# Nine DMAs a batch for the attention's operands, the loads of the maxima issued first, and one step of the routing moved ahead of a pair of gathers

**Profile.** One profiled execution on the slowest core, in us unless ns is written; L12 is line 12 of the kernel. 1 busy time (PEld: TensorE's weight loads), 2 busy tenths in 40 slices (PEclk: granted clock), 3 DMA queues, 4 the chain that ended last, 5 costly groups with the idle time before them and its releaser, 6 DMA issues.

```text
span 661.1 us, 14606 instructions
## 1 busy us (share of the span) xinstructions
PE 550.3 (83%) x4465; PEld 374.5 (57%) x4465; DVE 417.8 (63%) x1578; ACT 367.4 (56%) x867; POOL 373.7 (57%) x458
## 2 busy tenths in 40 slices
PE   3449999999997687989898979989986999999940
PEld 3338888899894233334343434343434888989940
DVE  6937657334337777789797978969723744444426
ACT  2125445455552267687777767867782555655620
POOL 3777756841323655566878774624243677765650
PEclk9999999999998579799898989989996999999985
DMA  8776647675442211112222221111021475555529
GB/s 278 238 225 208 202 141 233 194 240 180 150 135 71 62 56 56 56 55 59 67 72 67 69 68 56 52 55 42 19 82 54 141 225 190 177 166 178 161 63 358
DMA packets 66155, 86.02 MB, mean 130 GB/s; under 512 B 11424, under 2 KB 46976, under 8 KB 66080
## 3 DMA queue, kind: packets, MB, share of 16 engines
q1 hardware_dynamic: 53312, 63.29, 30.2%
q0 software_dynamic: 8640, 17.97, 8.9%
q10 hardware_dynamic: 4128, 3.83, 1.7%
HBM read 31.85 MB, written 30.56 MB: 94 GB/s over the span
## 4 chain that ended last, share of the span: by engine, by line
PE 44%; DVE 11%; POOL 11%; issue 11%; SPq 11%; DMA 6%; ACT 5%; POOLq 0%; ACTq 0%; DVEq 0%
PE ps L722 19%; PE ps L736 9%; DVE attn_nm L1351 4%; PE ps L1066 3%; PE ps L1035 3%; POOL x_rows L468 3%; PE ps L711 2%; SPq L1450 2%; DMA experts_x<-x_rows 2%; POOL attn_yg L1259 2%; SPq L851 2%; SPq L1454 2%; POOL route_rstd L300 1%; ACT attn_pt L1169 1%; DMA attn_qa<-attn_mT 1%
## 5 line engine op out<-in xcount | busy, mean ns | idle before, releaser
L1351 DVE TENSOR_REDUCE attn_nm<-ps 128x2 f32<-128x512 f32 x256 | 167.3, 682 | 38.3 <-PE ps L1051 37.5
L1169 ACT ACTIVATE attn_pt<-ps 128x512 f32<-128x512 f32 x256 | 146.2, 594 | 54.4 <-PE ps L1035 52.5
L722 PE MATMUL ps<-experts_xT,experts_w 128*128 128x256 f32 x680 | 168.6, 392 | 0.0
L793 DVE SCALAR_TENSOR_TENSOR experts_act<-ps,route_cols,experts_silu 128x256 f32<-128x256 f32 x170 | 81.1, 483 | 135.1 <-ACT experts_silu L757 126.2
L468 POOL DMA_INDIRECT x_rows<-route_xn,route_rows x128 | 126.5, 988 | 69.4 <-issue 35.6
L722 PEld LDWEIGHTS ps<-experts_xT,experts_w 128*128 128x128 f32 x680 | 124.9, 194 | 14.7
L1035 PE MATMUL ps<-attn_qa,attn_ka 64*128 64x256 bf16 x512 | 100.5, 287 | 26.8 <-ACT attn_pt L1169 17.1
L757 ACT ACTIVATE experts_silu<-ps,route_cols 128x256 f32<-128x256 f32 x170 | 80.2, 473 | 74.3 <-PE ps L722 71.8
L1051 PE MATMUL ps<-attn_ka,attn_qa 64*128 64x256 bf16 x512 | 102.0, 297 | 9.5 <-DVE attn_nm L1351 6.7
L736 PE MATMUL ps<-w_table,experts_act 128*128 x680 | 99.7, 283 | 1.0 <-ACT experts_y_tokens L769 0.7
L829 POOL DMA_INDIRECT y_tokens<-experts_y_tokens,experts_to x78 | 74.7, 958 | 38.6 <-ACT experts_y_tokens L774 22.2
(11 more groups left out here) (173 smaller groups left out, 679.2 us busy)
## 6 DMA issues: line engine op xcount, KB each, us to landing
experts_w<-w_table SPq DMA_DIRECT2D x85, 256.0 KB, 2.8
experts_x<-x_rows SPq DMA_DIRECT2D x85, 132.0 KB, 2.2
y_rows<-experts_y_tokens SPq DMA_DIRECT2D x46, 128.0 KB, 2.2
x_rows<-no_rows SPq DMA_DIRECT2D x24, 132.0 KB
kq_pieces<-attn_kqp SPq DMA_DIRECT2D x16, 192.0 KB
x_rows<-route_xn,route_rows POOLq DMA_INDIRECT x128
second_y<-y_tokens SPq DMA_DIRECT2D x8, 256.0 KB, 7.0
second_y<-y_tokens ACTq DMA_DIRECT2D x8, 256.0 KB, 7.8
```

The costliest lines, as they stand in the source:

```text
L722: mm = pe.matmul(ps[:, q % 2 * 2 + k, w * SLOTS:(w + 1) * SLOTS], m["w"][:, q % WR, at + k * P:at + (k + 1) * P], m["xT"][:, q % 2], start ...
L793: nc.vector.scalar_tensor_tensor(out=m["act"][:, q % 2, k], in0=ps[:, q % 2 * 2 + k, SLOTS:2 * SLOTS], scalar=route["col"](part, at, CH + ...
L1169: nc.scalar.activation(pt[:, g % 2, j, :], ps[:, SBK[h % 2], :], ACT.Exp, scale=SCALE).then_inc(exp_done, 1)
L1351: nc.vector.tensor_reduce(nm[:, qc, 2 * pair:2 * pair + 2], ps[:, SA[(UR * b + k) % len(SA)], :].rearrange("p (j t) -> p j t", t=S), AX.X, ...
```

**Starting point.**

- median of 3 runs: 663.46 us (663.06 to 667.69)
- the profiled execution's own time: 662.92 us
- its span: 661.1 us
- busy: TensorE, VectorE, GpSimd, ScalarE: 83%, 63%, 57%, 56%
- attention (about 200 to 495 us), DMA engines busy: 0.15 to 0.25
- mean granted TensorE clock: 0.934

**Task.**

```python
x = L0_attn_x                                    # 16 x 256 x 128, float32
x = x + 0.5 * _L0_ffn_ref(_layernorm(x), ...)    # gate, top 2 of 8 experts, silu, weighted sum
x = x + _L0_attn_ref(_layernorm(x), ...)
x = x + 0.5 * _L0_ffn_ref(_layernorm(x), ...)    # the same weights

# _L0_attn_ref: 16 heads of 4 numbers, on the left half of each token
left = x[..., :64]
q = (left @ Wq.T).reshape(N, S, 16, 4)           # k and v likewise
energy = einsum('nqhd,nkhd->nqkh', q, k)
att = softmax(energy / sqrt(8), axis=2)
out = einsum('nqkh,nkhd->nqhd', att, v).reshape(N, S, 64)
return out @ Wo.T + bo
```

**Patch.** The pieces go to DRAM as nine slots of 64 rows a batch: three pieces of the keys, three of the queries, the first piece of the queries again, and two slots of zeros. Every operand is loaded with the piece's row as the outermost dimension, so one DMA fills the keys' 36 rows of a half and another the queries' 39 rows (the last three are one row with its neighbours, two of them overwritten by the maxima). All nine products of pieces are thereby computed in place of six. A batch takes 3 stores, 4 operand loads and 2 loads of the maxima, where it took 1, 12 and 4. The zeros in DRAM, written once while the kernel starts, grow from 24 to 64 KB a batch. SyncE issues the maxima of batch s - 1 between the stores and the operand loads of batch s + 1. On GpSimd `route["pool_rstd"]` stands before the first pair of gathers.

```diff
-    kq_dram = nc.dram_tensor("kq_pieces", [NB, 4, 2, HALF, S], BF16)
+    kq_dram = nc.dram_tensor("kq_pieces", [NB, 3 * PIECES, HALF, S], BF16)
...
-    KP, KM = 24, 26
+    BLOCK = PIECES * DH
+    KP = BLOCK * PIECES + 1
+    KM = KP + 2
+    Q0 = PIECES
...
 def pool_step(pool, s, sl):
...
-        if valid(s + 4):
-            pool_gather(pool, s + 4, 0)
         g, u = turn(s, 0)
         if u == 0:
             route["pool_rstd"](pool, GROUPS + g)
+        if valid(s + 4):
+            pool_gather(pool, s + 4, 0)
...
 def dve_m(dve, b):
-        nc.vector.tensor_copy(mp[:, :, 0, :], nm[:]).then_inc(m_step, 1)
+        high, low = (mp[:, :, 0:2, i * HH:(i + 1) * HH] for i in range(2))
+        least = nm[:].rearrange("p c (r h) -> p c r h", r=2)
+        nc.vector.tensor_copy(high, least).then_inc(m_step, 1)
         wait(dve, m_step, b + 1)
-        nc.vector.tensor_tensor(mp[:, :, 1, :], nm[:], mp[:, :, 0, :], ALU.subtract).then_inc(m_ready, 1)
+        nc.vector.tensor_tensor(low, least, high, ALU.subtract).then_inc(m_ready, 1)
...
 def sp_pieces(sp, b):
-        sp.dma_start(kq_dram[b, 0:3].rearrange("a i c t -> (i c) a t"), kqp[:]).then_inc(pieces_out, 16)
+        for at, i, n in ((0, 0, PIECES), (Q0, 1, PIECES), (Q0 + PIECES, 1, 1)):
+            sp.dma_start(kq_dram[b, at:at + n].rearrange("a c t -> c a t"),
+                         kqp[i * HALF:(i + 1) * HALF, 0:n, :]).then_inc(pieces_out, 16)
...
 def sp_operands(sp, b, sl):
...
         for r in range(2):
-            heads = slice(r * HH * S, (r + 1) * HH * S)
-            kq = kq_dram[b].rearrange("a i (d h) t -> a i d (h t)", d=DH)[:, :, :, heads]
             kv, qv = (half(t[sl], r).rearrange("p h t -> p (h t)") for t in (ka, qa))
-            at = 0
-            for n in (3, 2, 1):
-                sp.dma_start(kv[at:at + n * DH, :], kq[0:n, 0]).then_inc(ops_in, 16)
-                at += n * DH
-            at = 0
-            for piece, n in enumerate((3, 2)):
-                sp.dma_start(qv[at:at + n * DH, :], kq[piece, 1].unsqueeze(0).broadcast_to([n, DH, HH * S])).then_inc(ops_in, 16)
-                at += n * DH
-            rows = kq_dram[b].rearrange("a i (d h) t -> (a i d) (h t)", d=DH)[5 * DH:5 * DH + KM - at, heads]
-            sp.dma_start(qv[at:KM, :], rows).then_inc(ops_in, 16)
+            k, q = (kq_dram[b, at, r * HH:(r + 1) * HH] for at in (0, Q0))
+            row, slot = NH * S, HALF * S
+            keys = bass.AP(tensor=k.tensor, offset=k.offset, ap=[[row, BLOCK], [0, PIECES], [1, HH * S]])
+            queries = bass.AP(tensor=q.tensor, offset=q.offset, ap=[[row, BLOCK + 1], [slot, PIECES], [1, HH * S]])
+            sp.dma_start(kv[0:BLOCK * PIECES, :], keys).then_inc(ops_in, 16)
+            sp.dma_start(qv[0:KM, :], queries).then_inc(ops_in, 16)
 
 def sp_max(sp, b, sl):
         wait(sp, mT_copied, b + 1)
-        for i in range(KM - KP):
-            for r in range(2):
-                at = NH * i + HH * r
-                sp.dma_start(half(qa[sl], r)[KP + i:KP + i + 1], mT[at:at + HH, :]).then_inc(m_in, 16)
+        for r in range(2):
+            sp.dma_start(half(qa[sl], r)[KP:KM], mT[r * NH:(r + 1) * NH, :]).then_inc(m_in, 16)
 
 def sp_step(sp, s, sl):
         if valid(s + 1):
             sp_pieces(sp, s + 1)
-            sp_operands(sp, s + 1, (sl + 1) % 4)
         if valid(s - 1):
             sp_max(sp, s - 1, (sl - 1) % 4)
+        if valid(s + 1):
+            sp_operands(sp, s + 1, (sl + 1) % 4)
...
-                act.dma_start(kq_dram[b, 3, 0, 0:3 * NH].rearrange("(n i) t -> n i t", i=2),
-                              no_rows[0:3 * NH // 2, :, 0:P].bitcast(BF16)).then_inc(kq_zeroed, 16)
+                act.dma_start(kq_dram[b, 2 * PIECES + 1:3 * PIECES].rearrange("a (n i) t -> (a n) i t", i=2),
+                              no_rows[0:HALF, :, 0:P].bitcast(BF16)).then_inc(kq_zeroed, 16)
```

More of the change, by code:

```diff
@@ L1030, in pe_cols @@
             if h == 0:
-                wait(pe, m_in, 64 * (b + 1))
+                wait(pe, m_in, 32 * (b + 1))
             if not first(n, 2):
@@ L1044, in pe_rows @@
             if k == 0:
-                wait(pe, ops_in, 16 * 12 * (b + 1))
+                wait(pe, ops_in, 16 * 4 * (b + 1))
                 if first(b, 4):
@@ L1186, in act_mT @@
         if not first(b):
-            wait(act, m_in, 64 * b)
+            wait(act, m_in, 32 * b)
         nc.scalar.activation(mT[:], ps[0:2 * NH, MISC_B, 0:P].bitcast(BF16), ACT.Copy).then_inc(mT_copied, 1)
@@ L1192, in act_project @@
         if not first(b):
-            wait(act, pieces_out, 16 * b)
+            wait(act, pieces_out, 48 * b)
         nc.scalar.activation(kqp[:, 0, :], ps[:, misc_bank("project", b), 0:S], ACT.Copy).then_inc(p0_done, 1)
@@ L1442, in sp_operands @@
             wait(sp, cols_ready, NH * (b - 3))
-        wait(sp, pieces_out, 16 * (b + 1))
+        wait(sp, pieces_out, 48 * (b + 1))
         for r in range(2):
-            heads = slice(r * HH * S, (r + 1) * HH * S)
-            kq = kq_dram[b].rearrange("a i (d h) t -> a i d (h t)", d=DH)[:, :, :, heads]
             kv, qv = (half(t[sl], r).rearrange("p h t -> p (h t)") for t in (ka, qa))
-            at = 0
-            for n in (3, 2, 1):
-                sp.dma_start(kv[at:at + n * DH, :], kq[0:n, 0]).then_inc(ops_in, 16)
-                at += n * DH
-            at = 0
-            for piece, n in enumerate((3, 2)):
-                sp.dma_start(qv[at:at + n * DH, :], kq[piece, 1].unsqueeze(0).broadcast_to([n, DH, HH * S])).then_inc(ops_in, 16)
-                at += n * DH
-            rows = kq_dram[b].rearrange("a i (d h) t -> (a i d) (h t)", d=DH)[5 * DH:5 * DH + KM - at, heads]
-            sp.dma_start(qv[at:KM, :], rows).then_inc(ops_in, 16)
+            k, q = (kq_dram[b, at, r * HH:(r + 1) * HH] for at in (0, Q0))
[4 more added lines that the diff above has]
+            sp.dma_start(qv[0:KM, :], queries).then_inc(ops_in, 16)
     def sp_max(sp, b, sl):
         wait(sp, mT_copied, b + 1)
-        for i in range(KM - KP):
-            for r in range(2):
-                at = NH * i + HH * r
-                sp.dma_start(half(qa[sl], r)[KP + i:KP + i + 1], mT[at:at + HH, :]).then_inc(m_in, 16)
+        for r in range(2):
+            sp.dma_start(half(qa[sl], r)[KP:KM], mT[r * NH:(r + 1) * NH, :]).then_inc(m_in, 16)
     def sp_step(sp, s, sl):
```

**Effect.** The edit saved 3.5% of the run time.

The kernel took 641.87 us (median of 4 runs, 641.71 to 642.53) beside 664.77 us before on the same chips (the three runs of the table above and a fourth): a ratio of 0.965, 95% interval 0.961 to 0.969, 22.9 us less. The profiled execution took 641.71 us, its span is 639.9 us. The time lies 3 us under the predicted range.

A forecast was written before the change was run, and what follows sets the result against it. No attention engine is full: SyncE's issues were taken to bound the first full steps, and ScalarE waits for GpSimd's routing numbers in the middle ones. 663.5 - 8 - 4 + 2 gave about 653.5 us, 8 times in 10 between 645 and 661.

The forecast's parts named there:

- SyncE's issues bound the first full steps, and the maxima's loads come last: First full attention steps: SyncE ends last, issuing seventeen DMAs one after the other, 12.4 us, the maxima's loads last.
- The nine DMAs take an estimated 5 to 6 us to issue: SyncE in an attention step: nine issues take 5 to 6 us, at 0.4 us a store and about 0.67 a load.
- Both DMA waits, 11.6 us, vanish, and 8 us of them count: TensorE's waits for maxima (9.1 us) and operands (2.5 us) should vanish; 8 us counted, as the next limit is near.
- Of ScalarE's 10.2 us, 4 count: Middle steps: of ScalarE's 10.2 us waiting for routing's numbers, 4 us counted as gain, since GpSimd becomes the limit itself.
- The routing's variance is not always ready that early: Middle steps, GpSimd: the variance may not be ready at the earlier place, one reason to count 4 of 10.2 us.
- The terms add: Whole kernel: gains of 8 us and 4 us and a cost of 2 us were summed, 663.5 to about 653.5 us.
- Operands half as large again and more zeros cost 2 us: DMA engines: 200 KB more operand loads a batch and 0.64 MB more zeros in the start, charged 2 us for both.
- The strongest way to a slower kernel: Attention: operand loads behind the maxima land too late, fifteen steps each pay 0.8 us with nothing won, about 675 us.

**Why the prediction was right in kind and wrong in size.**

**The main cause.** The attention runs in steps of 14 to 18 us, and two chains were nearly equally long in them. One is SyncE's row of DMAs, which ended with the maxima's loads 12.4 us after the store. The other is GpSimd's row of work, behind which ScalarE's routed rows waited. The change takes the DMAs of a step from seventeen to nine, and this shortens the first steps. It also moves the routing's `rstd` ahead of two gathers, and this shortens the middle steps, but only once the DMAs are few. The nine DMAs alone brought 8.8 us. The move alone brought nothing (666.1 us beside 662.9, 95% interval of the ratio 1.000 to 1.007), since TensorE's wait for the maxima grew from 9.1 to 18.1 us; with the nine DMAs and the maxima first it was worth 11.4 us (653.2 to 641.9). The order of SyncE's loads is worth the least: 0.4% without the move, which is within the noise, and some 1.3% with it (647.7 to 641.9 us). With all, the kernel took 641.9 us, 22.9 less than before. That the number of DMAs is the cost, and not the layout of the loads, is shown by cutting the four operand loads into twelve with the same bytes and layout: 684.1 us instead of 647.7, with 28.2 us of waits for the maxima.

The profiled executions show where each part acts, in us from store to store. GpSimd's waits are those for the last piece, for VectorE's two variances and for ScalarE ahead of the bias.

| what is in | first five steps | next eight | GpSimd's waits in the eight |
|---|---|---|---|
| nothing (before) | 80.1 | 138.2 | 19.5 |
| GpSimd's move, seventeen DMAs | 80.6 | 139.5 | 19.9 |
| nine DMAs | 71.7 | 139.0 | 20.2 |
| nine DMAs, maxima first | 71.1 | 139.2 | 20.3 |
| nine DMAs, move | 71.4 | 134.3 | 14.4 |
| all three | 70.6 | 130.7 | 11.0 |
| maxima first alone, seventeen DMAs | 86.9 | 141.2 | 22.4 |
| nine DMAs and move, operand loads cut into twelve | 86.8 | 146.8 | 27.3 |

The four kernels with nine DMAs take 70.6 to 71.7 us for the first five steps, whatever else is in, and the four with seventeen take 80.1 or more. The next eight steps less GpSimd's waits are 118.7 to 119.9 us in all eight kernels. So GpSimd's own work is the floor there, and a part is worth the waits that it takes from GpSimd. The move takes away most of the waits ahead of the bias (10.3 to 4.7 us) and puts others at the `rstd`, which now stands ahead of the gathers and waits for VectorE's variance: 6.4 us with the move alone, 4.8 with nine DMAs, 2.8 with the maxima first as well. In the step with the longest wait of the move alone, TensorE had stood 4.2 us for the maxima; GpSimd then waited 1.97 us for the last piece and 1.60 us for the variance. By these traces SyncE's chain decides what GpSimd's move is worth.

**Step by step.**

- *SyncE's issues bound the first full steps, and the maxima's loads come last.* Right. The first five steps went from 80.1 to 70.6 us. The 12.4 us that the prediction calls issues hold 1.8 us of waiting for the store.
- *The nine DMAs take an estimated 5 to 6 us to issue.* A little low: three stores 1.97 us, two loads of the maxima 1.51, four operand loads 0.76 to 0.86 each, 6.7 us in all. A store of the new form takes 0.63 us, not the 0.4 of the old one.
- *Both DMA waits, 11.6 us, vanish, and 8 us of them count.* The 9.1 us for the maxima vanished. The wait for operands did not: 2.5 us before, 2.9 us after, most of it now for loads that stand behind the maxima. The time gained was larger than predicted: the nine DMAs with the order brought 9.7 us, where 8 less the 2 us charged for bytes is 6. This is 3.7 of the 11.6 us by which the sum missed.
- *Of ScalarE's 10.2 us, 4 count, because GpSimd stood idle only 0.83 us before the bias.* This is the step that failed: the term measured 11.4 us, with the nine DMAs in. Its reason was a single step, of the kind with the routing's `rstd`. The other kind idles longer: over a pair of steps GpSimd waited 1.10 and 0.83 us ahead of the bias and 0.50 us ahead of the attention's `rstd`, 2.4 us in all, and the pair did shorten by 2.2 us, from 34.6 to 32.4. That GpSimd becomes the limit was right (17.05 and 15.36 us without a wait for another engine), but there was more room on the way to it. The profiled executions without and with the move are 13.4 us apart; 8.4 of these lie in the eight middle steps and 3.8 behind the last store, where the prediction counted nothing.
- *The routing's variance is not always ready that early.* Right, and it cost most where the DMAs were many: the waits for it are those at the `rstd` above.
- *The terms add.* They did not. The sum took a gain from GpSimd as if it were there whatever SyncE did; alone it was none. A wait in a profile does not tell what its removal brings, since another chain can end just before it, as here.
- *Operands half as large again and more zeros cost 2 us.* The first store after the attention's start comes 1.0 us later, but between the kernels with nine DMAs the same store moves by 1.5 us as well (203.97 to 205.42 us), so that no cost of the zeros is shown. The DMA engines' busy share between 300 and 400 us rises from 0.23 to 0.32, with 0.3 us of waits for operands in the eight middle steps. No run shows the 2 us.
- *The strongest way to a slower kernel: the operand loads, behind the maxima, land too late.* It is a real mechanism, and the number of issues decides on it. With seventeen DMAs the order alone gave 670.2 us and 21.5 us of waits for operands; with nine DMAs, the maxima first and the move in, 2.9 us were left.

The Trainium skill's page "DMA: Bandwidth & Descriptors", section "Issuing engines are not separate DMA queues", calls the sequencer's time to start a DMA "usually small relative to the DMA itself". The measurement decides otherwise here: before the change a load of the maxima took 0.63 us (median) to issue and landed 1.77 us later, and SyncE spent some 10.6 us of a step of 16 to 17.7 us issuing seventeen DMAs. The Trainium skill's page "SBUF — State Buffer", section "The DMA setup-cost knee", puts some 2 us of fixed time on every DMA, mostly completion; the trace agrees with 1.77 us for a 4 KB load.

TensorE's granted clock rose with the closer work. Its mean in the first five steps was 0.74 before and 0.81 after, in the next eight 0.96 and 1.00 (1.00 is the 2.4 GHz level, the rest falls at 1.2 GHz). In both kernels TensorE was busy only 2.1 to 2.4 of the 4 us from 204 to 208 us, and the clock then fell to 0.50; it was back at 1.00 from 240 us before and from 236 us after. In the first five steps the same 538 matmuls kept TensorE busy for 64.4 us before and 60.5 us after, so that up to 3.9 of the 9.6 us gained there can be the clock's. It does not explain the middle steps by itself: with GpSimd's move alone their clock was 0.98, and they took 139.5 us. No run changes the clock alone.

**What stays open.** How the gain of the first five steps divides between the waits and the clock; why the last piece came late in one step of the kernel with nine DMAs and the move; and the 3.3 us gained after the last store were not followed further.

**What to carry to other kernels.**

When two engines' chains through a pipelined step are nearly equally long, shorten both before judging either: one of them alone may show nothing, and its gain appears with the other. Count the issuing queue's time like an engine's: where issues of 0.4 to 0.85 us stand in a row, merge them first, then put the load that is wanted first in front. And read the idle time of an engine over a whole period of its pattern, not in one step of it.

**What the runs showed of the hardware.**

The issue time of a DMA here goes by the DMA far more than by its bytes: a load of 144 KB took 0.79 us to issue (median; 0.76 to 0.89), a third of it (48 KB) 0.61 us (0.59 to 0.74), a load of 8 KB of maxima 0.68 to 0.72 us (medians of three kernels), and one of 4 KB in the kernel before 0.63 us. A store of the same pieces as three DMAs in place of one was followed by its first dependent load 3.3 to 5.4 us after it began (where the operand loads come next), and in the kernel before, with one, 2.1 to 2.9 us: splitting costs more than the added issues of 1.6 us in some steps. A load of the maxima landed 1.77 us after its issue behind the old operand loads (2.80 us once) and 3.1 to 3.4 us behind the four larger ones.
